# Expert jobs placed by a list schedule with step budgets, some relus on another engine, and a reordered head

**Trace summary.** How to read it: one execution, slowest core, us unless ns; L and a number is a source line. 1 busy time by engine, 2 the same in 40 slices (tenths; PEclk the granted TensorE clock), 3 DMA queues, 4 the chain that set the end, 5 groups by cost and what they waited for, 6 DMA issues and landing times.

```text
span 715.9 us, 35719 instructions
## 1 busy us (share of the span) xinstructions
PE 695.5 (97%) x13848; PEld 648.2 (91%) x13848; DVE 549.8 (77%) x3289; ACT 411.1 (57%) x2622; POOL 127.8 (18%) x221
## 2 busy tenths in 40 slices
PE   8999999999999999999999999999999999998796
PEld 4889999999999999999999999999999999997786
DVE  4677777787787777888888788888888887877555
ACT  3555555556666666566666665666656566664242
POOL 3011111011010111111111111111111112122342
PEclk9999999999999999999999999999999999999999
DMA  8906000604522000064221001632210252332841
GB/s 306 362 17 241 7 7 6 239 10 169 182 85 88 14 14 15 10 230 141 92 92 55 22 18 48 238 136 94 88 30 12 102 197 95 103 106 94 302 165 53
DMA packets 45467, 76.71 MB, mean 107 GB/s; under 512 B 6284, under 2 KB 27090, under 8 KB 45170
## 3 DMA queue, kind: packets, MB, share of 16 engines
q1 hardware_dynamic: 40914, 68.33, 26.8%
q0 software_dynamic: 2368, 4.85, 2.4%
q10 hardware_dynamic: 2016, 1.25, 0.6%
HBM read 14.31 MB, written 21.04 MB: 49 GB/s over the span
## 4 chain that ended last, share of the span: by engine, by line
PE 90%; DMA 4%; DVE 3%; ACT 1%; issue 1%; POOL 0%; POOLq 0%; DVEq 0%; ACTq 0%
PE rs_bank L1147 33%; PE nz_bank L1147 22%; PE work L1147 11%; PE hid_bank_b L1147 10%; PE y_bank L1147 7%; PE hid_bank_a L1147 6%; DMA xs_sb<-rows,x_index 1%; DMA yg<-rows,pos 1%; DMA out<-o_sb 0%; ACT v_fac L714 0%; DMA ct_sb<-in_silu_in 0%; ACT hid_a L700 0%; DVE u L1040 0%; ACT n_fac L716 0%; DMA y_rows<-y_sb 0%
## 5 line engine op out<-in xcount | busy, mean ns | idle before, releaser
L1147 PE MATMUL nz_bank<-h_ring,wg 128*64 128x16 f32 x4088 | 207.5, 211 | 0.0
L708 ACT ACTIVATE r_fac<-rs_bank 128x8 f32<-128x8 f32 x512 | 91.2, 178 | 199.8 <-PE rs_bank L1147 196.9
L1147 PE MATMUL rs_bank<-s_ring,ws_sb 128*64 128x128 f32 x1024 | 195.0, 272 | 0.0
L1147 PEld LDWEIGHTS nz_bank<-h_ring,wg 128*64 128x64 f32 x4088 | 161.4, 136 | 1.2
L1147 PE MATMUL rs_bank<-mw,wg 128*64 128x8 f32 x2044 | 149.0, 202 | 0.5 <-DVE mw L1036 0.5
L1147 PE MATMUL rs_bank<-u,wg 128*64 128x8 f32 x2044 | 142.7, 207 | 0.3
L1032 DVE TENSOR_TENSOR_SCAN nz_bank<-r_fac,nz_bank 128x16 f32<-128x16 f32 x512 | 99.0, 193 | 51.2 <-ACT r_fac L708 32.2
L1147 PEld LDWEIGHTS rs_bank<-s_ring,ws_sb 128*64 128x64 f32 x1024 | 127.4, 136 | 9.4
L1036 DVE SCALAR_TENSOR_TENSOR mw<-v_fac,h_ring 128x8 f32<-128x8 f32 x512 | 85.7, 167 | 51.0 <-ACT v_fac L714 0.2
L1147 PEld LDWEIGHTS rs_bank<-mw,wg 128*64 128x64 f32 x2044 | 105.8, 135 | 18.3 <-DVE mw L1036 3.6
L714 ACT ACTIVATE v_fac<-nz_bank 128x8 f32<-128x8 f32 x512 | 90.7, 177 | 40.6 <-PE nz_bank L1147 0.3
(11 more groups left out here) (175 smaller groups left out, 1128.3 us busy)
## 6 DMA issues: line engine op xcount, KB each, us to landing
wx<-w_all SPq DMA_DIRECT2D x66, 578.0 KB, 3.5
rows<-zeros SPq DMA_DIRECT2D x3, 4096.0 KB, 14.5
w_all<-in_w SPq DMA_DIRECT2D x2, 2048.0 KB, 15.3
xs_sb<-rows SPq DMA_DIRECT2D x54, 64.0 KB, 2.9
rows<-y_sb SPq DMA_DIRECT2D x54, 64.0 KB, 1.5
x_sb<-in_x SPq DMA_DIRECT2D x1, 1920.0 KB, 8.5
out<-o_sb SPq DMA_DIRECT2D x19, 64.0 KB
out<-o_sb ACTq DMA_DIRECT2D x13, 64.0 KB
```

Source lines behind the costliest of these rows:

```text
L708: nc.scalar.activation(r_fac[:, k, :, 1], r_cols(q, t), ACT.Tanh, scale=0.5).then_inc(rn_ready, 1)
L1147: last = nc.tensor.matmul(out[c:c + COLS], weights[:, c:c + COLS], moving, start=start, stop=stop, skip_group_check=skip_group_check)
```

**Starting point.**

| what | before |
|---|---|
| time, median of 3 runs | 719.67 us (719.57 to 720.21) |
| the profiled execution's own time | 717.93 us |
| its span | 715.9 us |
| TensorE matmul busy | 695.5 us (97%) |
| VectorE busy | 549.8 us (77%) |
| ScalarE busy | 411.1 us (57%) |
| GpSimd busy | 127.8 us (18%) |
| VectorE relu and result instructions | second-half relu 0.32 to 0.34 us each, result of B 0.28 us each |

**Computes.**

```python
def step(carry, inp):                       # 512 times, in order
    h_ssm, h_rnn = carry
    bxt, dxt, gxt, iht = inp
    h_ssm = jax.nn.silu(h_ssm @ A.T + bxt)
    y_ssm = h_ssm @ Cw.T + Cb + dxt
    hh = h_rnn @ W_hh.T + b_hh
    i_r, i_z, i_n = jnp.split(iht, 3, axis=-1)
    h_r, h_z, h_n = jnp.split(hh, 3, axis=-1)
    r = jax.nn.sigmoid(i_r + h_r)
    z = jax.nn.sigmoid(i_z + h_z)
    n = jnp.tanh(i_n + r * h_n)
    h_rnn = (1.0 - z) * n + z * h_rnn
    y_rnn = h_rnn @ proj_w.T + proj_b
    return ((h_ssm, h_rnn), gxt[:, :1] * y_ssm + gxt[:, 1:2] * y_rnn)
...
for e in range(n_experts):                  # 8 experts, 128 -> 512 -> 128
    ye = jax.nn.relu(x @ w1[e] + b1[e]) @ w2[e] + b2[e]
    out = out + jnp.where((expert_idx == e)[:, None], ye * expert_w[:, None], 0.0)
...
mod = (_silu(c) @ wmod)                     # six vectors of 128 for each sequence
ga = (2 * (ga >= 0) - 1) * jnp.maximum(jnp.abs(ga), 0.25)      # gb likewise
h = _layernorm(x) * (1 + ca) + sa
x = x + ga * mixer(h)
h = _layernorm(x) * (1 + cb) + sb
x = x + gb * experts(h)
```

**Patch.** Before step 512 the units are now placed by a list schedule. At each place of a step it takes the first kind in a preference list whose next unit has its inputs ready by the schedule's own count and for which the engine that has to read the result has room. That room is a budget per step of 16: instructions for ScalarE, nanoseconds for VectorE. A second-half relu goes to VectorE if its budget in that step allows, else to ScalarE. Behind step 512 the units left over keep the old order and the old two or three per step.

The final steps of tiles (`GATHER_AT`, `OUT_AT`) move to other steps of 16. In the head, the zero fills of four PSUM banks are cut to the columns that are used and are all issued ahead of the modulation matmuls, the z projection of tile 0 goes to a bank of its own, and the modulation arithmetic moves from the head to steps 9 to 13.

```diff
+PICK = ("ABCXD", "BDCAX")
+DVE_COST = (270, 215)
+DVE_ROOM = (0, 0, 0, 215, 0, 270, 270, 0, 215, 0, 0, 0, 0, 270, 270, 215)
+DVE_EARLY = {2: 15, 4: 15, 9: 23, 10: 23}
+ACT_ROOM = (1, 1, 1, 1, 2, 1, 2, 1, 1, 1, 2, 2, 1, 1, 2, 2)
...
+    def ok(unit, u, place, first):
+        kind, n, h = unit
+        new = n == first
+        if kind == "X":
+            return new or may(("C", n - 1, 0), u, place)
+        if kind == "A":
+            return may(("X", n, 0), u, place) and (new or (may(("C", n - 1, h), u, place) and ("D", n - 1, h) in ready))
+        if kind == "C":
+            return may(("A", n, h), u, place) and ("A", n, 1) in ready and (new or ("B", n - 1, h) in ready)
+        if kind == "D":
+            return may(("A", n, h), u, place) and (new or may(("B", n - 1, 1), u, place))
+        return may(("C", n, h), u, place) and ("D", n, 1) in ready
...
+    def home(unit, u, place):
+        kind, n, h = unit
+        if kind == "D" or unit[0::2] == ("B", 0):
+            return "PE"
+        if (kind == "B" or kind != "X" and h) and dve_used.get(u, 0) + DVE_COST[kind == "B"] <= dve_room(u):
+            return "DVE"
+        if kind != "B" and act_ops.get(u + (place > 0), 0) < ACT_ROOM[(u + (place > 0)) % T]:
+            return "ACT"
+        return None
...
+            while place < ROOM - taken(u):
+                for kind in PICK[place > 0]:
+                    unit = head[kind][0] if head[kind] else None
+                    where = home(unit, u, place) if unit and ok(unit, u, place, first) else None
...
-                u += (6 - u) % (T // 2) if k >= 2 else (14 - u) % T
+                u += min((14 - u) % T, (5 - u) % T if k >= 2 else T)
...
-OUT_AT = {j: u + (2 if u + 2 < NT * T else 0) for j, u in FINAL_AT.items()}
+OUT_AT = {j: u + (0 if u + 2 > NT * T else 2 if u % T == 2 else 1) for j, u in FINAL_AT.items()}
...
+                elif second:
+                    ge(eng, w1b_ready, 2 * i + h + 1)
+                    nc.scalar.activation(hid_b[:, h, :], hid_bank[1][:, 0:P], ACT.Relu,
+                                         bias=bias1(i, 2 * h + 1)).then_inc(relu_b_ready, 1)
...
-            fill(nz_bank[0])
-            fill(nz_bank[1])
+            fill(nz_bank[0][:, 0:3 * P])
+            fill(nz_bank[1][:, 0:3 * P])
+            fill(rs_bank[0][:, 0:2 * P])
+            fill(rs_bank[1][:, 0:2 * P])
...
-            fill(rs_bank[0])
...
-                    ge(eng, n_seeded, 2 * j + 2)
-                    mm(work[:, 0:P], w_sb[:, W_IH + P:W_IH + 2 * P], h1T[:, q, :],
+                    if j > 0:
+                        ge(eng, n_seeded, 2 * j + 2)
+                    mm((work if j else y_bank)[:, 0:P], w_sb[:, W_IH + P:W_IH + 2 * P], h1T[:, q, :],
...
             pre(0, 0, 0)
-            fill(rs_bank[1])
             eng.wait_ge(w_loaded, 48)
-            for part in (1, 2, 4, 3):
+            for part in (1, 3, 2, 4):
...
+                if c == 0 and BIAS_STEPS <= t < BIAS_STEPS + 5:
+                    modulation(t - BIAS_STEPS)
```

More of the change, by code:

```diff
@@ L138, in rows_at, with order_of_units @@
     return dispatch_at(k, DISPATCH_STEPS - 1) + 1
-def schedule():
-    at, u, used = {}, 0, 0
+def order_of_units(k):
+    first, end = SLOT0[k], SLOT0[k + 1] if k < NG - 1 else len(ORDER)
+    todo = [("X", first, 0)]
+    for n in range(first, end):
+        todo += [("A", n, 0), ("A", n, 1)]
+        if n > first:
+            todo += [("B", n - 1, 0), ("B", n - 1, 1)]
+        if k == NG - 1 and n + 1 in SLOT_OF:
+            todo += [("X", n + 1, 0)]
+        todo += [("C", n, 0), ("C", n, 1)]
+        if k < NG - 1 and n + 1 < end:
+            todo += [("X", n + 1, 0)]
+        todo += [("D", n, 0), ("D", n, 1)]
+    return todo + [("B", end - 1, 0), ("B", end - 1, 1)]
@@ new lines, in schedule, with may, dve_room @@
+def schedule():
+    at, on_act, ready, act_ops, dve_used = {}, set(), {}, {}, {}
+    def may(event, u, place):
+        return event in ready and ready[event] <= (u, place)
+    def ok(unit, u, place, first):
[10 more added lines that the diff above has]
+        return may(("C", n, h), u, place) and ("D", n, 1) in ready
+    def dve_room(u):
+        return 270 if u // T < DVE_EARLY.get(u % T, 0) else DVE_ROOM[u % T]
+    def home(unit, u, place):
[7 more added lines that the diff above has]
+        return None
+    u = 0
+    for k in range(NG - 1):
+        first, end = SLOT0[k], SLOT0[k + 1]
+        head = {"X": [], "A": [], "B": [], "C": [], "D": []}
+        for unit in order_of_units(k):
+            head[unit[0]].append(unit)
+        u = max(rows_at(k) + 4, u)
+        while any(head.values()) and u < NT * T:
+            place = 0
+            while place < ROOM - taken(u):
+                for kind in PICK[place > 0]:
+                    unit = head[kind][0] if head[kind] else None
+                    where = home(unit, u, place) if unit and ok(unit, u, place, first) else None
+                    if where:
+                        break
+                else:
+                    break
+                head[kind].pop(0)
+                at.setdefault(u, []).append(unit)
+                ready[unit] = (u, place + 1)
+                if where == "ACT":
+                    act_ops[u + (place > 0)] = act_ops.get(u + (place > 0), 0) + 1
+                    ready[unit] = (u + (place > 0) + 1, 0)
+                    if unit[2]:
+                        on_act.add(unit)
+                if where == "DVE":
+                    dve_used[u] = dve_used.get(u, 0) + DVE_COST[kind == "B"]
+                    ready[unit] = (u + 1, 1)
+                place += 1
+            u += 1
@@ L148, in room @@
     def room(u):
-        if u >= NT * T:
-            return 3 if u < NT * T + T else 2
-        return ROOM - taken(u)
+        return 3 if u < NT * T + T else 2
+    u, used = NT * T, 0
     for k in range(NG):
[L154 to L165, removed]
@@ L166, in schedule @@
-        todo += [("B", end - 1, 0), ("B", end - 1, 1)]
         if rows_at(k) + 4 > u:
             u, used = rows_at(k) + 4, 0
-        for i, what in enumerate(todo):
+        for i, what in enumerate(order_of_units(k)):
+            if what in ready:
+                continue
             if i == 1:
@@ L175, in schedule @@
             used += 1
-    return at
+    return at, on_act
 def pre_steps():
@@ L191 @@
 PRE_AT, RSTD_AT = pre_steps()
-UNITS = schedule()
+UNITS, ON_ACT = schedule()
 Y_STEP = {SLOT_OF[i]: u for u, what in UNITS.items() for kind, i, second in what
@@ L658, in _ @@
             clear(s_ring, 0, 8, S_WIDE)
-            eng.wait_ge(mod_filled, 2)
-            nc.scalar.copy(mod[:, 3 * P:6 * P], nz_bank[1][:, 0:3 * P]).then_inc(mod_copied, 1)
             def pre_transposed(j, q):
@@ L681, in copy_z @@
                 ge(eng, iz_filled, j + 1)
-                nc.scalar.activation(z_cols(q, 0, P), work[:, 0:P], ACT.Identity,
+                nc.scalar.activation(z_cols(q, 0, P), (work if j else y_bank)[:, 0:P], ACT.Identity,
                                      bias=gate_bias[:, 1:2]).then_inc(z_seeded, 1)
@@ L689, in exponentials, with leaves_by_act, leave_psum @@
                 nc.scalar.activation(sp[:, :], ld[:, :], ACT.Tanh, scale=0.5).then_inc(sp_ready, 1)
-            def leave_psum(kind, i):
+            def leaves_by_act(kind, i, second):
+                return kind in "XAC" and (not second or (kind, i, second) in ON_ACT)
+            def leave_psum(kind, i, second):
+                h = kind == "C"
                 if kind == "X":
@@ L696, in leave_psum @@
                     nc.scalar.copy(xT[:, n % 2, :], rows_bank(n)).then_inc(xT_ready, 1)
+                elif second:
+                    ge(eng, w1b_ready, 2 * i + h + 1)
+                    nc.scalar.activation(hid_b[:, h, :], hid_bank[1][:, 0:P], ACT.Relu,
+                                         bias=bias1(i, 2 * h + 1)).then_inc(relu_b_ready, 1)
                 else:
-                    h = kind == "C"
                     ge(eng, w1a_ready, 2 * i + h + 1)
@@ L728, in step @@
                 for place, (kind, n, second) in enumerate(UNITS.get(g - 1, [])):
-                    if place > 0 and not second and kind in "XAC":
-                        leave_psum(kind, n)
+                    if place > 0 and leaves_by_act(kind, n, second):
+                        leave_psum(kind, n, second)
                 if exists(j):
@@ L757, in step @@
                 for kind, n, second in UNITS.get(g, [])[0:1]:
-                    if not second and kind in "XAC":
-                        leave_psum(kind, n)
+                    if leaves_by_act(kind, n, second):
+                        leave_psum(kind, n, second)
                 for j in range(NS):
@@ L769, in _ @@
             eng.wait_ge(seed_step, SEED_STEPS)
+            eng.wait_ge(bank_filled, 3)
+            seed_r(0)
+            seed_s(0)
             eng.wait_ge(mod_taken, 3)
@@ L772, in _ @@
             pre_transposed(0, 0)
-            eng.wait_ge(bank_filled, 3)
```

(38 more changed lines are left out.)

**Outcome.** Faster: a run takes 1.0% less time than it did.

The changed kernel takes 711.41 us (709.89 to 712.51, 4 runs) against 719.62 us before (718.16 to 720.21): a ratio of 0.9895 with a 95% interval of 0.9873 to 0.9918, or 8.2 us less. Run once more beside other kernels on another occasion it took 710.85 us against 718.38 us, a ratio of 0.9892 (0.9874 to 0.9911).

What follows compares the result with a forecast made beforehand. The prediction took the recurrence chain through TensorE, ScalarE and VectorE as the bound, lengthened by waits that units cause. It summed 719.7 - 10 (loop) - 1 (head) + 1.5 (tail) to about 709.5 us, range 703 to 716 us.

Steps and rivals of the forecast that it cites:

- loop: 512-step recurrent stretch: about 18 us of 636 us lie above 1.205 us a step; 10 us of them expected to go.
- head: Before the recurrence: moving fills into the modulation-input wait and modulation arithmetic behind the start brings the first step about 1 us forward.
- tail: Behind step 512: more fourth-group units spill there and delay the gather of that group's results, adding 1.5 us.
- The wait that the forecast rested on: Transpose X, one step behind a half whose relu occupies its bank: TensorE stands 0.48 us, the step takes 1.88 us.
- the relus on ScalarE: In the loop: second-half relus add load to ScalarE, which has idle time ahead of its recurrent instructions; no separate size.
- TensorE waits for a relu's bank: Loop: X stands 0.48 us for ScalarE's relu; the list schedule places X once that relu has had a step to finish.
- The budgets keep VectorE free in crowded steps: Loop: VectorE's relus and results stay out of steps with dispatch or layer norm work; no separate size.
- the named path: Tail: the fourth group's gather (4.27 us), on the final chain, starts only when its last unit is done; 1.5 us.
- the other side: Budgets block places, ten or more slots' worth of units move to the tail, loop gains little: about 724 us; slower 0.08.

**Why the prediction was right.**

The forecast was 709.5 us, with 703 to 716 us as the range; the kernel took 711.41 us. All three terms had the right sign: loop -10 forecast and -9.1 measured, head -1 and -1.7, tail +1.5 and +2.9. That the loop came so close is partly luck. The wait that the forecast rested on was worth 6.2 us, but removing it alone gave almost nothing, and what made it pay, the relus on ScalarE, stood in the forecast as a cost.

**Main cause.** The loop of 512 recurrent steps got 9.1 us shorter (635.9 to 626.8 us), and it takes two things together. The first is the list schedule with its delay: a unit is placed only when the instruction it waits for has had a step to finish. A unit that stands holds up the recurrence's matmuls behind it in TensorE's order. The second is half of the second relus on ScalarE, so that no step has a relu and an expert result on VectorE. Each alone gives little: with the old unit schedule put back the loop took 635.1 us (the kernel 716.7 us); with that and the second relus of unit A, half of all second relus, on ScalarE 633.7 us (714.6 us); with the list schedule and all relus on VectorE 633.7 us as well (714.8 us); with the list schedule and those of A on ScalarE 626.6 us (707.3 us). The last two of these had no budgets at all.

The single steps show why. The list schedule removed the waits, which had cost 6.2 us, but with all relus on VectorE it put a relu and a result into the same step 20 times, for 5.9 us; the old order never did. In the old order the relus on ScalarE relieved VectorE, but three steps became slow (1.81 to 1.82 us, against 1.25 to 1.38 us), with a unit waiting for a relu that ScalarE does a step late, and the waits of 6.2 us stayed. What the delay alone is worth isn't shown: the changed kernel without it took 757.9 us, but its order has waits that the old one never had.

**TensorE waits for a relu's bank: right.** The prediction named one wait, a transpose one place behind a relu that still holds its PSUM bank. Before, 11 steps had this pair, nine of them took 1.87 to 1.88 us, and all together they cost 6.2 us above 1.205 us a step; after, there are none. The forecast put 18 us of the loop above 1.205 us a step; the starts of the single steps give 20.1 us. The two use different columns of the bank: the relu reads the first 128, the transpose writes the next 128. The Trainium skill says on this, in "PSUM — Partial Sum Buffer", section "PSUM bank collisions raise a hardware error": "Semaphore-guard PSUM by bank × quadrant (by bank is the simple version), not by address." The kernel's wait is of that kind, and the trace shows its price, 0.48 us of TensorE standing; no run here let the two overlap. The same page, section "Engine vs sequencer instructions", states that matmuls start and complete in program order. By that rule a standing unit holds the recurrence, and the trace agrees: behind the transpose that stood, the step took 1.88 us.

But the wait isn't cured by moving the transpose. With it one place later in the fixed order, the loop took 638.4 us, because 13 steps then had the next slot's first unit waiting for ScalarE's copy of the rows, for 7.7 us. Both fixed orders that were tried have a reader too close somewhere. With the list schedule and its delay, and all relus on VectorE, no step took 1.7 us or more.

**The budgets keep VectorE free in crowded steps: right in sign, but the smaller part.** The prediction gave the budgets by step as the second source of the gain, and saw the relus on ScalarE only as added load. That was its mistake. Most of this part is the number of expert instructions that VectorE has in one step: with all relus left on VectorE, 20 steps had two of them, for 5.9 us, and with A's second relus on ScalarE and no budget none had, and the loop was as short as the changed kernel's (626.6 and 626.8 us). The budgets add about 2 us of loop to that: with four filler matmuls left out that stood and waited (next paragraph) it took 624.4 us, and the steps with a relu or result on VectorE lay 4.3 us above 1.205 us a step, against 6.5 us without budgets. In the changed kernel the wait of those fillers took this back. In the time of the whole kernel no gain from the budgets shows: 711.4 and 710.9 us with them, 709.2 us with these fillers left out too, 707.1 us with the relus of step 6 moved to ScalarE besides, and 707.3 us without budgets. Budgets leave four more units for the tail, whose price isn't settled; the rest isn't explained.

**The relus on ScalarE cost too, in one place nobody looked at.** 2.6 of the 11.1 us that still lie above 1.205 us a step came from 4 steps of 1.80 to 2.02 us. In them a filler matmul, there only to fill TensorE's room, waited for a relu that ScalarE does a step late. With these fillers left out the loop took 624.4 us and the kernel 709.2 us.

**Head: right, somewhat small.** The fill no longer stands in front of the first transpose, which starts 0.77 us earlier, although its input came 0.54 us later in this trace (the instruction that writes it ended at 9.05 instead of 8.51 us). The rest comes behind the transpose and no run splits it. The first scan came 1.7 us earlier in the first trace, and 1.8 to 2.5 us earlier in those of the other kernels with the same head. With the old schedule and the new head the kernel took 716.7 us, a ratio of 0.9960.

**Tail: right sign, forecast at half of what it was.** The forecast let the spilled units delay the gather of the fourth group's results, for 1.5 us. Seven more units stand behind step 512 (218 instead of 211). TensorE's busy time in the tail rose by 1.4 to 1.6 us in the two traces of the changed kernel, and the tail by 2.9 and 3.4 us. What that gather brings was used 1.4 and 2.2 us later behind the last scan than before, so the named path held for half to two thirds of it. What the rest is made of stays open. The chain there runs through gathers and stores whose landing differs from run to run: TensorE's longest wait for gathered rows was 2.2 us before and 3.5 and 4.5 us in the two traces after. With 18 more units moved there, the traced tail grew by 3.4 and 3.7 us, or 0.2 us a unit, but run side by side the two kernels' medians differ by only 0.6 us (711.4 against 710.9 us), so the price of a unit isn't settled.

**Why not the other side.** The strongest way to slower was that budgets leave so many places empty that ten slots' worth of units move to the tail. It was 7 units, under one slot (a slot has nine). Without any budget 214 instead of 211 units stand there, so the budgets moved 4 of them. That it was so few because a relu that finds no room on VectorE goes to ScalarE is argued and not shown.

**What to carry to other kernels.**

When side work is threaded into a recurrence on an in-order engine, place each piece by when its input and its buffer are free, with a full step in between. In the fixed orders tried here, moving the reader only moved the wait, and an unready reader is dear: without the delay the same kernel took 757.9 us instead of 711.4 us. Then count what the engine on the recurrent chain must do per step, and hand the second large instruction to another engine; here that gave most of the gain, and step-by-step budgets about 2 us of loop on top. Filler work deserves the same care as real work, since a filler that waits for a bank holds the chain just as well.

**What the runs showed of the hardware that was not expected.**

The granted TensorE clock held at 1.00 in nearly every stretch of the loop in all kernels, but not in the one without the readiness delay. Its last stretch of the loop, and one before it (TensorE alone; us, busy (x), clock, DMA share, GB/s):

```profile
600.00:620.00 20.00, 18.97 (x394) 1.00 0.40 141
...
660.00:681.00 21.00, 18.64 (x276) 0.67 0.17 56
```

0.67 is a mixture of the two levels, 2.4 and 1.2 GHz. In that stretch steps of 2.99 and 3.57 us stood among others of 2.09 to 2.13 us, with waits of TensorE in them, and matmuls ran slower on top of the waits: those of the state space part (`rs_bank<-s_ring,ws_sb`) took 354 ns in the mean against 272 ns in the stretch at 1.00. So part of the 44 us that its loop lost is clock and not waiting; how much wasn't separated. Before the run this loop was expected to lose 8 us.

Two savings that are each worth 1.4 us of loop alone were worth 8.5 us together (635.1 to 626.6 us; the medians say 2.1, 1.9 and 9.4 us). Either of them tried alone on the old kernel would have been credited with a sixth of what the two are worth.
